# A decoder layer: third weighing divided around the next unit's first scores, K in seven transfers, sums per head, and a feed-forward end with a longer lag

**Profile.** How to read it: one execution, slowest core, us unless ns; L and a number is a source line. 1 busy time by engine, 2 the same in 40 slices (tenths; PEclk the granted TensorE clock), 3 DMA queues, 4 the chain that set the end, 5 groups by cost and what they waited for, 6 DMA issues and landing times. The chain is left out here.

```text
span 2702.5 us, 57236 instructions
## 1 busy us (share of the span) xinstructions
PE 2459.4 (91%) x21361; PEld 1675.6 (62%) x21552; DVE 2198.8 (81%) x4491; ACT 1924.6 (71%) x4347; POOL 656.7 (24%) x965
## 2 busy tenths in 40 slices
PE   5899999999999999998896999999999999999777
PEld 3788887888888887887552444444444444444444
DVE  5577777776777777766798999999999999999666
ACT  4566555565566555553686999999999999999722
POOL 2445544344445444342264000000000000000000
PEclk8999999999999999999997999999999999999889
DMA  2011111000001111000253999999999999999610
GB/s 54 15 23 24 24 25 25 21 23 13 22 22 24 24 25 25 21 11 16 71 127 71 193 199 203 200 203 201 200 198 198 198 200 202 199 198 202 144 51 12
DMA packets 926283, 263.88 MB, mean 98 GB/s; under 512 B 882484, under 2 KB 920120, under 8 KB 925240
## 3 DMA queue, kind: packets, MB, share of 16 engines
q1 hardware_dynamic: 926008, 260.21, 47.2%
HBM read 43.72 MB, written 15.08 MB: 22 GB/s over the span
## 5 line engine op out<-in xcount | busy, mean ns | idle before, releaser
L2054 DVE TENSOR_REDUCE gmax<-a_ps 128x1 f32<-128x512 f32 (+1 forms) x1664 | 1003.6, 662 | 11.4 <-PE a_ps L1946 5.3
L2024 ACT ACTIVATE prob<-e_ps,bias,sq_all 128x1024 int16<-128x1024 f32 (+1 forms) x896 | 981.3, 1096 | 37.5 <-PE e_ps L1956 37.1
L1956 PE MATMUL e_ps<-K,Q3T 128*128 128x512 bf16 (+1 forms) x1601 | 483.3, 374 | 88.3 <-ACT prob L2024 59.3
L1946 PE MATMUL a_ps<-K,Q3T 128*128 128x512 bf16 (+1 forms) x1536 | 510.4, 373 | 18.6 <-DVE ln L2083 15.9
L919 DVE SCALAR_TENSOR_TENSOR conv<-raw,cw,conv 128x1024 f32<-128x1024 f32 x192 | 283.7, 1479 | 58.7 <-ACT conv L745 56.8
L1956 PEld LDWEIGHTS e_ps<-K,Q3T 128*128 128x128 bf16 x1664 | 125.9, 97 | 287.4 <-ACT prob L2024 236.0
L1972 PEld LDWEIGHTS o_ps<-Vq,pT 128*128 128x128 f16 (+1 forms) x6528 | 227.4, 96 | 90.9 <-DMA pT<-prob 14.5
L1946 PEld LDWEIGHTS a_ps<-K,Q3T 128*128 128x128 bf16 x1664 | 151.5, 97 | 158.5 <-DVE gmax L2054 37.5
L437 PE MATMUL pj<-xnT,wk 128*128 128x512 f32 x512 | 237.8, 604 | 1.1 <-PEq L75 0.9
L1972 PE MATMUL o_ps<-Vq,pT 128*128 128x16 bf16 (+1 forms) x6528 | 232.5, 170 | 6.8 <-DMA pT<-prob 5.6
L744 ACT COPY raw<-pj 128x512 f32<-128x512 f32 x128 | 74.8, 584 | 212.1 <-PE pj L437 212.1
(11 more groups left out here) (254 smaller groups left out, 4526.2 us busy)
## 6 DMA issues: line engine op xcount, KB each, us to landing
wk<-in_L_attn_W_qkvz SPq DMA_DIRECT2D x16, 768.0 KB, 4.4
K<-k_parts SPq DMA_DIRECT2D x16, 600.4 KB, 6.9
k_parts<-k3T SPq DMA_DIRECT2D x25, 384.0 KB, 4.1
cx<-in_ctx SPq DMA_DIRECT2D x25, 256.0 KB, 4.1
pT<-prob SPq DMA_TRANSPOSE x384, 3.9
wo<-in_L_attn_W_out SPq DMA_DIRECT2D x16, 256.0 KB, 2.7
lane_n_dram<-NT SPq DMA_DIRECT2D x256, 8.0 KB, 1.5
lane_n<-lane_n_dram SPq DMA_DIRECT2D x16, 128.0 KB, 2.0
```

Source lines behind the costliest of these rows:

```text
L1946: nc.tensor.matmul(a_ps[(i % UNITS + k) % ARING][:, 0:ga(k).stop - ga(k).start], Q3T[:, which(j, i), t * P:(t + 1) * P], K[hp][:, ga(k)], ...
L1956: last = nc.tensor.matmul(e_ps[(i + k) % 2][:, s - lo:e - lo], Q3T[:, which(j, i), t * P:(t + 1) * P], K[hp][:, s:e], start=True, stop=True)
L2024: nc.scalar.activation(prob[parity(i)][:, ge(k)], e_ps[(i + k) % 2][:, 0:ge(k).stop - ge(k).start], ACT.Exp, bias=bias[parity(i)][:, 0:1], ...
L2054: nc.vector.tensor_reduce(gmax[parity(i)][:, k:k + 1], a_ps[(i % UNITS + k) % ARING][:, 0:ga(k).stop - ga(k).start], AX_X, ALU.max).then_i ...
```

**Old kernel.**

- time, median of 3 runs: 2703.42 us (2701.25 to 2709.82)
- profiled execution's own time: 2704.27 us
- its span: 2702.5 us
- PE / DVE / ACT busy, whole span: 91% / 81% / 71%
- 1500 to 1600 us: PE / DVE / ACT busy, DMA share: 91.4 / 98.3 / 96.5 us, 1.00
- 2400 to 2500 us: the same: 91.7 / 98.5 / 96.6 us, 1.01
- attention, first to last exponential: 1482.6 to 2544.3 us
- two successive units' first exponentials start at: 1904.81 and 1913.06 us
- ACT waits for `e_ps`, 1800 to 2200 us (48 units): 14.8 us in 49 waits
- PE waits for `pT` from DMA, whole span: 20.1 us in 31 waits
- DVE waits for `bp` from DMA, until 2555.74 us: 3.73 us
- PE waits for `wd` from DMA, until 2579.13 us: 2.61 us
- first feed-forward matmul: 2579.13 us
- 8 PE transposes of `h` in the last tile: 1.98 us

**Task.**

```python
x = x + delta_rule_layer(layernorm(x))              # W_qkvz, convolution, scan, W_out
x = x + xattn(layernorm(x), ctx)
x = x + ffn(layernorm(x))

def xattn(x, cond):                                 # x: 1024 tokens x 256, cond: 6404 rows x 256
    q = (x @ Wq + bq).reshape(1, 1024, 16, 16)
    k, v = (cond @ Wkv + bkv) split in two, 16 heads of 16
    q, k = _fq_sym(q / 4, axis=-1), _fq_sym(k, axis=-1)    # rounded to -127..127 times a scale
    v = _fq_sym(v, axis=keys)
    attn = softmax(q @ k.T)
    attn = _fq_unsigned(attn, axis=-1)              # rounded to 0..255 times max/255
    return (attn @ v) @ Wp + bp

def ffn(x):                                         # 256 -> 1024 -> 256
    h = silu(x @ w_gate) * (x @ w_up)
    h = keep the two largest of |h| in each group of four
    return h @ w_down
```

**Change tried.**

- The third piece of a unit's weighing is divided at chunk 41: chunks 32 to 40 stay in their step, chunks 41 to 50 come one step later, right behind the next unit's first scores.
- `o_ps` holds the outputs of all 8 units of a head, and `sums` those of a head by parity; DVE copies and sums once a head and not once a unit.
- Of the 13 groups for the maxima, one now goes with step 0 and two with each other step (before: two with each and one with the last).
- K of a head is loaded in seven transfers, over four units; `wp`, `bp`, `wg` and `wu` are allocated and loaded at the start of the attention, `wd` at the start of the projection.
- The third layernorm runs in the projection's block. In the feed-forward part PE's order is gate(t+1), turn(t-1), up(t+1), contract(t-1) in place of gate(t+1), up(t+1), turn(t), contract(t); ACT and DVE are reordered to fit.

```diff
@@ -1801,17 +1804,20 @@
 REST_LAG = 2
 KEEP_LAG = 1
 WEIGH_LAG = 8
+SPLIT = 41
 FIND_AHEAD = 1
-def load_head(sp, K, k_dram, h, done):
-
-    sp.dma_start(K[0:KR], k_dram[h * KR:(h + 1) * KR, :]).then_inc(done, 16)
-
-
-def phase_attention(nc, sem, consts, Q3T, sq_all, Vq, K0, k0_in, k_dram, att):
+def load_head(sp, K, k_dram, h, done, groups=range(GROUPS)):
+
+    for k in groups:
+        columns = slice(k * GE, min((k + 1) * GE, KEYS))
+        sp.dma_start(K[0:KR, columns], k_dram[h * KR:(h + 1) * KR, columns]).then_inc(done, 16)
...
-        sums = [sb(f"sums{i}", [P, GROUPS]) for i in range(2)]
+        sums = [sb(f"sums{i}", [P, NT, GROUPS]) for i in range(2)]
...
         def a_groups(k):
 
-            return range(k * GE // GA, min((k + 1) * GE // GA, AGROUPS))
+            return range(max(2 * k - 1, 0), 2 * k + 1)
...
-            def reload(j, hh, par):
+            def reload(j, hh, par, n):
 
                 sp.wait_ge(e_read, at(j, GROUPS, NT * (par + 1), 0))
-                load_head(sp, K[par], k_dram, hh, head_in[par])
+                load_head(sp, K[par], k_dram, hh, head_in[par], range(2 * n, min(2 * n + 2, GROUPS)))
 
             sp.wait_ge(zeros_ready, 1)
             load_head(sp, K[1], k_dram, 1, head_in[1])
+            wp, bp, wg, wu = weights
+            wp_in, wg_in, wu_in = loaded
+            sp.dma_start(wp[:], dram["Wp"].rearrange("(k p) n -> p k n", p=P)).then_inc(wp_in, 16)
+            sp.dma_start(bp[:], dram["bp"].partition_broadcast(P)).then_inc(wp_in, 16)
+            sp.dma_start(wg[:], dram["w_gate"].rearrange("(k p) n -> p k n", p=P)).then_inc(wg_in, 16)
+            sp.dma_start(wu[:], dram["w_up"].rearrange("(k p) n -> p k n", p=P)).then_inc(wu_in, 16)
             sp.wait_ge(const_ready, 1)
             for j in range(NH // 2):
                 for i in range(UNITS):
                     for p in range(len(PIECES)):
                         turn(j, i, p)
-                    if i == 0 and j > 0:
-                        reload(j - 1, 2 * j + 1, 1)
-                    if i == NT and j < NH // 2 - 1:
-                        reload(j, 2 * j + 2, 0)
+                    if i < NT // 2 and j > 0:
+                        reload(j - 1, 2 * j + 1, 1, i)
+                    if NT <= i < NT + NT // 2 and j < NH // 2 - 1:
+                        reload(j, 2 * j + 2, 0, i - NT)
...
-                    pe.wait_ge(head_in[hp], 16 * (j + 1 + i // UNITS))
+                    pe.wait_ge(head_in[hp], 16 * GROUPS * (j + 1 + i // UNITS))
...
-            def weigh(j, i, p):
+            def weigh(j, i, p, late=False):
 
                 hp, t = head(i)
-                pe.wait_ge(turned[parity(i)][p], 16 * (same_parity(j, i) + 1))
+                if not late:
+                    pe.wait_ge(turned[parity(i)][p], 16 * (same_parity(j, i) + 1))
                 c0, c1 = piece_chunks(p)
                 if p == 0:
-                    reach(pe, att_done, at(j, 1, i, 0))
+                    if t == 0:
+                        reach(pe, att_done, which(j, i))
                     pe.wait_ge(rest_read, at(j, 1, i, 1))
-                if p == len(PIECES) - 1:
-                    c1 = CH
+                final = p == len(PIECES) - 1
+                if final:
+                    c0, c1 = (SPLIT, CH) if late else (c0, SPLIT)
                 for c in range(c0, c1):
                     keys = min(P, KEYS - c * P)
-                    last = nc.tensor.matmul(o_ps[:, 0:HD], pT[parity(i)][0:keys, c, :].bitcast(F16),
+                    last = nc.tensor.matmul(o_ps[:, t * HD:(t + 1) * HD], pT[parity(i)][0:keys, c, :].bitcast(F16),
                                             Vq[0:keys, which(j, i), c, :], start=(c == 0), stop=(c == CH - 1))
-                last.then_inc(pv_done, 1)
+                if late or not final:
+                    last.then_inc(pv_done, 1)
 
             def turn_rest(j, i):
 
                 pe.wait_ge(e_read, at(j, GROUPS, i, GROUPS))
-                reach(pe, att_done, at(j, 1, i, 0))
+                if head(i)[1] == 0:
+                    reach(pe, att_done, which(j, i))
...
             def step(j, s, i, k, more):
                 if i < UNITS:
                     score(j, i, k)
+                ending = lagging(j, s, WEIGH_LAG + 1)
+                if ending and piece_ending(ending[1]) == len(PIECES) - 1:
+                    weigh(j, ending[0], len(PIECES) - 1, late=True)
...
-            each_pair(step, WEIGH_LAG)
+            each_pair(step, WEIGH_LAG + 1)
...
                     act.wait_ge(bias_ready, at(j, 1, i, 1))
-                    reach(act, sum_ready, at(j, 1, i - 1, 0))
+                    if t == 0:
+                        reach(act, sum_ready, which(j, i) - 1)
...
-                                     accum_out=sums[parity(i)][:, k:k + 1]).then_inc(e_read, 1)
+                                     accum_out=sums[hp][:, t, k:k + 1]).then_inc(e_read, 1)
...
             def add_sums(j, i):
 
                 hp, t = head(i)
+                if t < NT - 1:
+                    return
                 dve.wait_ge(e_read, at(j, GROUPS, i, GROUPS))
-                nc.vector.tensor_reduce(total[:, bass.ds(2 * j + i // NT, 1), t], sums[parity(i)][:], AX_X,
-                                        ALU.add).then_inc(sum_ready, 1)
+                nc.vector.tensor_reduce(total[:, which(j, i), :], sums[hp][:], AX_X, ALU.add).then_inc(sum_ready, 1)
 
             def finish(j, i):
 
                 hp, t = head(i)
+                if t < NT - 1:
+                    return
                 dve.wait_ge(pv_done, at(j, len(PIECES), i, len(PIECES)))
-                nc.vector.tensor_copy(att[:, t, bass.ds((2 * j + i // NT) * HD, HD)], o_ps[:, 0:HD]).then_inc(att_done, 1)
+                h = which(j, i)
+                nc.vector.tensor_copy(att[:, :, h * HD:(h + 1) * HD],
+                                      o_ps[:, 0:NT * HD].rearrange("p (t d) -> p t d", t=NT)).then_inc(att_done, 1)
...
-                    finish(j, weighed[0])
-            each_pair(step, WEIGH_LAG)
-            dve.wait_ge(sum_ready, NH * NT)
+                ending = lagging(j, s, WEIGH_LAG + 1)
+                if ending and piece_ending(ending[1]) == len(PIECES) - 1:
...
-        wp = sb("wp", [P, KD, D])
-        bp = sb("bp", [P, D])
+        wp, bp, wg, wu = weights
+        wp_in, wg_in, wu_in = loaded
+        wd = sb("wd", [P, FC, D])
+        wd_in = sem("wd_in")
         attT = [sb(f"attT{i}", [P, KD, P]) for i in range(2)]
-        wp_in, at_full, attT_ready = sem("wp_in"), sem("p_at_full"), sem("attT_ready")
+        at_full, attT_ready = sem("p_at_full"), sem("attT_ready")
         bp_added = sem("bp_added")
         y_full, y_step = sem("y_full"), sem("y_step")
+        xnT = sb("xn3T", [P, KD, TOK])
         with ExitStack() as inner:
+            norm = Norm(nc, inner, sem, "ln3", x_sb, ident)
             at_ps = [inner.enter_context(nc.psum_tensor(f"at_ps{i}", [P, 2 * KD, P], F32)) for i in range(2)]
             y_ps = [inner.enter_context(nc.psum_tensor(f"y_ps{i}", [P, 2 * D], F32)) for i in range(2)]
             block = inner.enter_context(nc.Block())
...
-                sp.dma_start(wp[:], dram["Wp"].rearrange("(k p) n -> p k n", p=P)).then_inc(wp_in, 16)
-                sp.dma_start(bp[:], dram["bp"].partition_broadcast(P)).then_inc(wp_in, 16)
+                sp.dma_start(wd[:], dram["w_down"].rearrange("(k p) n -> p k n", p=P)).then_inc(wd_in, 16)
...
                     project(t)
+                norm.tensor(pe)
...
                     last.then_inc(attT_ready, 1)
+                norm.scalar(act, xnT)
...
-        xnT = sb("xn3T", [P, KD, TOK])
-        wg, wu = sb("wg", [P, KD, F]), sb("wu", [P, KD, F])
-        wd = sb("wd", [P, FC, D])
-        wg_in, wu_in, wd_in, xnT_done = sem("wg_in"), sem("wu_in"), sem("wd_in"), sem("xn3T_done")
-        with ExitStack() as inner:
-            norm = Norm(nc, inner, sem, "ln3", x_sb, ident)
-            block = inner.enter_context(nc.Block())
-
-            @block.sync
-            def _(sp):
-                sp.dma_start(wg[:], dram["w_gate"].rearrange("(k p) n -> p k n", p=P)).then_inc(wg_in, 16)
-                sp.dma_start(wu[:], dram["w_up"].rearrange("(k p) n -> p k n", p=P)).then_inc(wu_in, 16)
-                sp.dma_start(wd[:], dram["w_down"].rearrange("(k p) n -> p k n", p=P)).then_inc(wd_in, 16)
-
-            @block.tensor
-            def _(pe):
-                norm.tensor(pe)
-
-            @block.scalar
-            def _(act):
-                norm.scalar(act, xnT)
-
-            @block.vector
-            def _(dve):
+                dve.wait_ge(y_step, NT)
                 norm.vector(dve)
...
-            def expand(t):
-                for w, ps, full, read in ((wg, g_ps, g_full, sg_ready), (wu, u_ps, u_full, h_ready)):
-                    for f in range(FH):
-                        if t > 0:
-                            pe.wait_ge(read, FH * (t - 1) + f + 1)
```

(79 more changed lines are left out.)

**Effect.** Run time went up by 0.85%.

The changed kernel takes 2731.92 us (median of 5 runs, 2729.44 to 2733.59) beside 2707.87 us for the kernel before (2701.25 to 2714.79): a ratio of 1.0085, 95% interval 1.0062 to 1.0107. It is slower, where 2666 us were forecast. The profiled execution has a span of 2730.3 us, 27.8 us above the 2702.5 us of before.

What follows compares the result with a forecast made beforehand. DVE and ACT were taken to bind the attention together. Gains of 17 us (attention units), 2 (K), 5 (end) and 14 (feed-forward), less 1 (early weights), summed to 37 us: 2666 us, range 2652 to 2684.

Steps and rivals of the forecast that it cites:

- moving ten matmuls behind the next scores: Attention, each unit's first exponential: removes ACT's 0.25 us idle behind PE's 19 weighing matmuls, putting ACT's floor at about 8.0 us.
- VectorE's spared copies and sums: Attention, DVE: seven in eight of the output copies and sums go, about 0.12 us a unit, DVE's floor 8.0 to 8.13.
- K in seven transfers: Attention: K in pieces spares some of PE's 20 us of waits for `pT`, gaining 2 us.
- early weights: Start of the attention: the early weight loads delay the first transposes once, costing perhaps 1 us.
- The end: After the attention: `bp` and `wp` ready save about 3 us, `wd` and a block boundary about 2, feed-forward about 14.
- A tile inside: Feed-forward: up(t+1) covers ACT's copy, so a tile falls from 13.47 to PE's 12.6 us, 0.9 us on six tiles.
- the other changes of this part: Feed-forward: last contraction but one (3.7 us) moves under the last tile's choosing; first ones leave up(2)'s way (another 5 us).
- DMA as the strongest way to the slow side: Attention: transposes or smaller K transfers pace units at 8.5 us, losing 32 us against 19 won: 2716 us; slower 0.03.

**Why the prediction was wrong.**

**What set the time.** The attention went from 1061.1 to 1111.9 us, the rest of the kernel gained 23.1 us. The main cause is the place of the ten weighing matmuls that the change moved one step later: on TensorE they now stand in front of the three transposes of the unit's rest, whose result ScalarE must copy before its second exponential. This stretched the usual one of the 128 units from 8.25 to 8.53 us. With the third piece of the weighing undivided again and all else kept, the unit was 8.24 us and the attention 35.7 us shorter, and the kernel took 2699.95 us (before on that chip: 2713.30). With five matmuls moved in place of ten the second exponential came 1.61 us after the first, against 1.74 with ten and 1.44 with none. The second cause is the once-a-head copy of the outputs, behind two or more maxima on VectorE: the next head's transposes wait for it. With the copy ahead of them the attention was 17.8 us shorter. With both undone it took 1061.1 us, and the kernel 2678.56 us, a ratio of 0.9874.

**The step that failed: moving ten matmuls behind the next scores would free ScalarE's 0.25 us.** The wait was read as TensorE's weighing standing in front of the first scores. In truth the scores wait for ScalarE itself: their buffer is one of two, and the exponential two groups earlier has to leave it. Changed kernel, with nine weighing matmuls ahead of the scores:

```profile
1906.70 1.18 ACT L2045 ACTIVATE prob<-e_ps,bias,sq_all 128x1024 int16<-128x1024 f32 x1
...
1908.02 0.60 PE L1968 MATMUL e_ps<-K,Q3T 128*128 128x512 bf16 x2 [0.36 <-ACT prob L2045]
...
1908.75 1.21 ACT L2045 ACTIVATE prob<-e_ps,bias,sq_all 128x1024 int16<-128x1024 f32 x1 [0.23 <-PE e_ps L1968]
```

The kernel with the piece undivided, nineteen ahead:

```profile
1909.16 1.18 ACT L2041 ACTIVATE prob<-e_ps,bias,sq_all 128x1024 int16<-128x1024 f32 x1
...
1910.49 0.61 PE L1968 MATMUL e_ps<-K,Q3T 128*128 128x512 bf16 x2
...
1911.21 1.20 ACT L2041 ACTIVATE prob<-e_ps,bias,sq_all 128x1024 int16<-128x1024 f32 x1 [0.24 <-PE e_ps L1968]
```

The scores start 0.14 us after that exponential's end in the one (1907.88 to 1908.02) and 0.15 us in the other (1910.34 to 1910.49), and ScalarE goes on 0.87 us after it in both; in the kernel before it was 0.90 us (1903.91 to 1904.81). So the ten matmuls ahead of the scores lay in TensorE's slack, 0.36 us of it once they were gone, and the division gave at most 0.03 us, not 0.25. The row said which instruction released ScalarE; it didn't say what had released that instruction, and this was not followed.

**What the step also left out: what stands behind the new place.** The prediction counted what came off in front of the scores and nothing for what was put in front of the next consumer. The trace of before has the rest's transposes from 1905.39 to 1905.81 and ScalarE's copy at 1906.00, right when its first exponential ends: there was no slack there, so ten matmuls went from a place with slack to one without. By the Trainium skill (PSUM — Partial Sum Buffer, "Engine vs sequencer instructions") ScalarE's queue is strictly first in, first out, and matmuls start and complete in program order; the trace agrees, for in a unit whose second scores end at 1901.39 the second exponential starts only at 1901.96, behind the copy at 1901.69.

**VectorE's spared copies and sums, forecast at 0.12 us a unit: worth 0.01 us at most.** VectorE was 98.4% busy, and was taken for a bound beside ScalarE. With the piece undivided and the head's copy first, its share fell to 97.2% and the unit went from 8.25 to 8.24 us. ScalarE's sequence set it: 1.44 us from first to second exponential, five more at 1.18 to 1.19, and 0.9 us across the last, with the wait for the freed buffer in it. A busy share of 98% next to another engine with a recurring wait of a quarter of a microsecond was a sign of nearness, not of a bound.

**The copy once a head: not priced at all.** It was seen as fewer instructions. That it waits for a later point and that others wait for it was not followed; at 15 head's ends it cost 1.17 us each (2.91 against 1.74), 17.5 us, and 17.8 us came back when it was put first.

**K in seven transfers, 2 us gained; early weights, 1 us lost: neither shown as forecast.** The 20.1 us of TensorE's waits for the transposed probabilities count the same waits twice, once for weight loads (14.5 us) and once for matmuls (5.6 us). In the kernel before, seven units took 0.3 to 0.9 us longer than the usual 8.25, 3.5 us in all; with the piece undivided, the copy first and K in seven transfers none of them does. But in all six kernels with seven transfers the second unit, which follows the first loads, took 10.04 to 10.77 us and not 8.25; in the kernel just named TensorE waits there once for 1.95 us for transposed probabilities. With the new end and the early weights alone, K in one transfer, that unit took its 8.25 us; the attention was 3.3 us longer, but in four units 400 us and more behind the loads. So no run shows a cost of the early weights by themselves, and whether seven transfers alone or together with the weights delay the second unit stays open, as no run takes them apart.

**The end: right, and undersized.** Forecast were 5 us up to the first gate matmul and 14 us behind it; measured 4.2 and 19.0. With the new end and the early weights alone the ratio was 0.9915 (0.9898 to 0.9932). A tile inside was to come down from 13.47 to 12.6 us and took 11.20, over five tiles a gain of 11.4 us where 5.4 was forecast for six; the other changes of this part gave 7.6 us where 8.7 was forecast. The transposes had been put at 1.98 us, from the last tile, where the clock was lower; inside they take 1.04 us, in the kernel before as well.

**DMA as the strongest way to the slow side: wrong mechanism.** The forecast had the transposes or the K transfers pace the units, at 8.5 us each. That the usual unit came out at 8.53 us is chance: the DMA share fell from 1.01 to 0.93 with the slower pace and was 0.98 at the old pace with the two main costs undone, and in the changed kernel TensorE waited for the transposes twice in the whole attention, 2.9 us in all.

**What to carry to other kernels.**

Before moving work away from in front of a wait, follow the wait one step further: if the instruction that releases it is itself waiting for the engine that waits, the work in front of it is free where it stands, as long as it is done before that release. Then look at the new place as at the old: what is next in that engine's order behind it, who consumes that, and how much slack does the consumer show.

When small operations are gathered into one, put the gathered one first in its step if others wait for it; its number of waiters stays while its chance to be late grows. And measure the parts of a many-part change apart: here a gain of 23 us and losses of 36 and 18 us (51 together, as they overlap) were one number.

**What the runs showed of the hardware.**

TensorE's clock made the same code differ. From the last exponential to the end the changed kernel took 135.7 us, and 129.9 us in the kernel with the piece undivided and the copy first, though these parts are instruction for instruction the same. The first stretch of the gate matmuls, changed kernel, and then the other:

```profile
2625.00:2638.00 13.00, 12.14 (x24) 5.36 (x25) 2.39 (x3) 4.42 (x6) 0.00 (x0) 0.80 0.00 0
```

```profile
2577.00:2590.00 13.00, 12.47 (x29) 5.62 (x30) 4.79 (x6) 4.69 (x7) 0.00 (x0) 1.00 0.00 0
```

The clock granted was 0.80 on average in the one, a mixture of the levels 1.2 and 2.4 GHz, and 1.00 in the other; the first eight gate matmuls took 5.78 and 3.67 us. In the 18 and 17 us before, in the projection and the layernorm, TensorE had been idle for 30 and 34% of the time (granted 0.78 and 0.80). In the other five kernels with the new end the same eight matmuls took 5.31 to 5.58 us and the end 135.0 to 135.9 us, so the full clock was the exception. Why one came out at full clock is not settled, and a comparison of 5 us at such a place needs the clock beside it.

In the changed kernel's last tile, after TensorE had been 3.58 us without work, eight transposes took 1.97 us and the contraction 5.33 us, at a mean clock of 0.64, against 1.04 and 3.62 us in the tiles before. A duration taken from a kernel's last stage is not one of its steady state.
